# First item of the pipeline: k product behind q's, squares ahead of cross-attention copies, second group's residual behind the turns of k

**Profiler page.** One profiled execution on the slowest core, in us unless ns is written; L12 is line 12 of the kernel. 1 busy time (PEld: TensorE's weight loads), 2 busy tenths in 40 slices (PEclk: granted clock), 3 DMA queues, 4 the chain that ended last, 5 costly groups with the idle time before them and its releaser, 6 DMA issues.

```text
span 369.9 us, 9059 instructions
## 1 busy us (share of the span) xinstructions
PE 349.1 (94%) x3038; PEld 230.6 (62%) x3038; DVE 293.2 (79%) x1173; ACT 308.7 (83%) x910; POOL 207.7 (56%) x222
## 2 busy tenths in 40 slices
PE   5987698998989999999999999999999998999997
PEld 5775375676766466755665576657665675476655
DVE  3667987997999779986998699959995998686263
ACT  2466679999979899999999899989998998899651
POOL 1675757667756647664776377627771776173100
PEclk9899989999999999999999999999999999999999
DMA  7900000000000000000000000000000000000001
GB/s 233 347 37 1 0 3 3 0 3 3 2 1 3 2 0 3 3 0 2 3 0 2 3 1 2 3 2 2 2 1 2 3 2 3 28 2 2 30 2 57
DMA packets 2691, 7.31 MB, mean 20 GB/s; under 512 B 429, under 2 KB 925, under 8 KB 2645
## 3 DMA queue, kind: packets, MB, share of 16 engines
q1 hardware_dynamic: 1845, 4.41, 3.5%
q10 hardware_dynamic: 720, 1.99, 1.6%
q0 software_dynamic: 80, 0.33, 0.3%
HBM read 5.68 MB, written 1.05 MB: 18 GB/s over the span
## 4 chain that ended last, share of the span: by engine, by line
PE 59%; DVE 17%; ACT 9%; issue 3%; DVEq 0%; ACTq 0%
PE ps L416 16%; PE ps L690 6%; PE ps L663 6%; PE ps L722 6%; PE ps L715 6%; PE ps L591 5%; DVE pp L1192 4%; PE ps L626 4%; PE ps L592 4%; ACT pp L946 4%; DVE cs L1173 2%; DVE sn L1176 2%; DVE ss L1184 1%; PE ps L610 1%; DVE shared L1161 1%
## 5 line engine op out<-in xcount | busy, mean ns | idle before, releaser
L416 PE MATMUL ps<-wqkv_raw,xs 128*128 128x512 f32 x192 | 101.8, 632 | 2.4 <-DVE sn L1176 2.4
L946 ACT ACTIVATE pp<-pp,nm 128x128 f32<-128x128 f32 x256 | 99.0, 394 | 0.1
L351 POOL TENSOR_TENSOR cs<-cs,sn 128x512 f32<-128x512 f32 x64 | 81.5, 1274 | 7.9 <-DVE sn L1176 7.3
L344 POOL TENSOR_TENSOR pp<-pp,pri 128x512 f32<-128x512 f32 x64 | 66.3, 1040 | 17.0 <-DVE pri L1199 16.2
L1192 DVE CUSTOM_DVE_ANT_0 pp<-ps,tb,rr 128x128 f32<-128x128 f32 x256 | 74.4, 347 | 0.5
L363 POOL TENSOR_SCALAR ssc<-ss 128x16 f32<-128x16 f32 x32 | 7.8, 244 | 91.7 <-DVE ss L1184 91.7
L1173 DVE TENSOR_TENSOR cs<-ps,ctab 128x512 f32<-128x512 f32 x64 | 43.8, 685 | 8.0 <-ACT sqr L865 7.9
L946 ACT ACTIVATION_READ_ACCUMULATOR pp<-pp,nm 128x1 f32 x256 | 49.5, 193 | 0.0
L416 PEld LDWEIGHTS ps<-wqkv_raw,xs 128*128 128x128 f32 x192 | 31.5, 191 | 28.0 <-issue 23.7
L1184 DVE TENSOR_REDUCE ss<-sqr 128x16 f32<-128x1024 f32 x32 | 38.5, 1203 | 10.9 <-ACT sqr L865 10.9
L690 PEld LDWEIGHTS ps<-rT 64*128 64x128 f32 x512 | 31.2, 187 | 23.5 <-issue 23.5
(11 more groups left out here) (143 smaller groups left out, 565.4 us busy)
## 6 DMA issues: line engine op xcount, KB each, us to landing
wqkv_raw<-in_wqkv_dram SPq DMA_DIRECT2D x2, 768.0 KB, 15.7
out_dram<-shared SPq DMA_DIRECT2D x3, 256.0 KB, 2.3
w_raw<-in_w_dram ACTq DMA_DIRECT2D x1, 682.0 KB, 9.0
xt<-in_x_dram SPq DMA_DIRECT2D x2, 256.0 KB, 6.9
wo_raw<-in_wo_dram ACTq DMA_DIRECT2D x1, 512.0 KB, 11.0
xt<-in_x_dram SPq DMA_DIRECT2D x1, 512.0 KB, 12.6
w_raw<-in_w_dram ACTq DMA_DIRECT2D x1, 384.0 KB, 14.5
ct<-in_ctx_dram SPq DMA_DIRECT2D x2, 180.0 KB, 8.1
```

Source lines behind the costliest of these rows:

```text
L344: T(pp[m.j][:, a, :, :], pp[m.j][:, a, :, :], pri[m.j][:, a * 4:a * 4 + 4].unsqueeze(2).to_broadcast([128, PAIRS, 128]), ALU.mult).then_in ...
L351: T(cs[m.j][:, part], cs[m.j][:, part], sn[m.j][:, part], ALU.add).then_inc((aq_done, ak_done)[s], 1)
L416: mm(ps[:, bank, :], xs[:, m.b, 0:N], wqkv_raw[:, m.layer, part * INNER:(part + 1) * INNER], start=True, stop=True).then_inc((q_ps, k_ps, ...
L946: A(pp[m.j][:, a, c, :], pp[m.j][:, a, c, :], ACT.Exp, bias=nm[m.j][:, a * 4 + c:a * 4 + c + 1], scale=-1.0, accum_out=psum_[m.j][:, a * 4 ...
```

**Starting point.**

- time, median of 3 runs: 372.02 us (371.24 to 372.96)
- profiled execution: 371.68 us, its span 369.9 us
- PE busy: 349.1 us (94%)
- ACT busy: 308.7 us (83%)
- DVE busy: 293.2 us (79%)
- POOL busy: 207.7 us (56%)

**Task.**

```python
x = x + tanh(g_xattn) * cross_attention(layernorm(x), ctx_768)   # 16 x 128 x 128, context 16 x 120 x 96
# _L0_ffn_ref on layernorm(x), two layers, each:
h = shift_token(x)
q, k, v = split(h @ wqkv)                     # 8 heads of 64
q = l2norm(q) * qs; k = l2norm(k) * ksc
q, k = rotary_xpos(q, k)
...
x = x + local_attention(q, k, v) @ wo
# shift, layernorm, gated gelu hidden layer, residual
x = x + tanh(g_ffn) * that
```

**Modification.** In step -5 TensorE runs item 0's k product directly behind its q product, ahead of the second group's probability transposes. ScalarE squares item 0's q ahead of the copy of the third group's transposed tokens (`tokens_out(2)`), and in step -4 its k ahead of the copy of the second group's transposed probabilities (`probs_out(1)`). VectorE runs the second group's residual behind item 0's turns of k instead of ahead of them. All other steps keep their order.

```diff
@@ -761,6 +761,8 @@
                     tokens_T(g)
                 if on(5):
                     project_q(at(5), n)
+                if n == -5:
+                    project_k(at(5), n)
                 if (G := in_step(n, 6)) is not None:
                     hidden(G, 0, n)
                 if (g := x_at(n, 10)) is not None:
@@ -787,7 +789,7 @@
                     hidden(G, 2, n)
                 if n == -2:
                     last_weights()
-                if on(5):
+                if on(5) and n > -5:
                     project_k(at(5), n)
                 if (G := in_step(n, 6)) is not None:
                     back(G, 0)
@@ -990,6 +992,8 @@
                     weights_out(at(0))
                 if (G := in_step(n, 7)) is not None:
                     chunk(G, 1)
+                if n == -4:
+                    squares(at(4), 1)
                 if (g := x_at(n, 8)) is not None:
                     probs_out(g)
                 if (G := in_step(n, 7)) is not None:
@@ -999,7 +1003,7 @@
                     context_affine(g)
                 if n == -7:
                     w1_out(1)
-                if on(4):
+                if on(4) and n > -4:
                     squares(at(4), 1)
                 if (g := x_at(n, 7)) is not None:
                     norm_out(g)
@@ -1017,6 +1021,8 @@
                     norms(g)
                 if on(3):
                     rows_out(at(3))
+                if n == -5:
+                    squares(at(5), 0)
                 if (g := x_at(n, 13)) is not None:
                     tokens_out(g)
                 if on(0):
@@ -1303,7 +1309,7 @@
                     maxima_(at(3), 1)
                 if on(2):
                     inverse(at(2), 0)
-                if (g := x_at(n, 9)) is not None:
+                if (g := x_at(n, 9)) is not None and g != 1:
                     residual(g)
                 if on(3):
                     maxima_(at(3), 0)
@@ -1311,6 +1317,8 @@
                     maxima(g)
                 if on(5):
                     turns(at(5), 1)
+                if n == -5:
+                    residual(1)
                 if (G := in_step(n, 6)) is not None:
                     update(G)
                 if n == 4:
```

**Effect.** Change in run time: +0.39%.

The changed kernel takes 373.14 us (median of 21 executions, 370.75 to 375.93), the kernel before 372.41 us (21 executions, 369.92 to 373.98): ratio 1.0039, 95% interval 1.002 to 1.0057. The medians lie 0.73 us apart and the means (373.44 and 372.08 us) 1.36 us; by the ratio, taken over all executions, the change costs about 1.45 us (0.0039 x 372.02), where 0.5 us less was forecast. The profiled execution of the changed kernel took 374.33 us, its span 372.5 us (before 371.68 and 369.9 us).

The account below looks back on a forecast made before the run. TensorE was taken as the limit over the whole kernel, with VectorE setting the pace at 31 to 40 us, where the change acts. Turns 0.47 us sooner, about 0.5 us reaching the end: 372.02 - 0.5 = 371.5 us, range 370.3 to 372.4.

Parts of the forecast that it names:

- ScalarE's square of q can start sooner and with it VectorE's turns: First item: ScalarE's square of q can start at 32.87 instead of 33.34 us, VectorE's turns of q 0.47 us sooner.
- the k product fits the idle stretch: First item's k product runs at about 32.1 instead of 34.08 us, its square done before the reduce needs it.
- the later copies are hidden: Cross-attention copies come about 0.6 us later, hidden because the 1.12 us residual now stands behind the turns of k.
- VectorE's full run behind it moves up by the same 0.47 us: Behind the first item's turns of q, from about 33.6 us: VectorE's nearly full run comes 0.47 us sooner.
- Later the order is unchanged, so the shift passes through: Rest of the kernel: about 0.5 us of the earlier start reaches the end, 372.02 - 0.5 = 371.5 us.
- The way to slower that was named: Later copies hold up the cross-attention's chain, the low-clock stretch grows: about 373.2 us; slower by over 0.5% had chance 0.05.

**Why the prediction was wrong.**

The forecast was 0.5 us less; measured were about 1.45 us more (ratio 1.0039; the medians, 373.14 and 372.41 us, lie 0.73 us apart), and 1.2 us more when the changed kernel was measured again on another occasion (1.0033). A change of 0.39% is within the half percent that had been given a chance of 0.83, but it has the other sign, and 373.14 us lies above the range of 370.3 to 372.4 us.

**The main cause.** GpSimd's scaling of the second item's k (1.04 us) now begins between the third and fourth of VectorE's scalings that make the second cross-attention group's result, and the fourth waits for it: 1.07 us instead of 0.34. TensorE's transposes of that result come 0.66 us later. With nothing added to the changed kernel but a wait that holds GpSimd's scaling back until the four are done, it took 371.14 us where the kernel before took 371.20 (ratio 0.9995, 0.9972 to 1.0018): the whole loss is gone. With the residual's move alone, on the kernel before, the four scalings took 3.01 us as in the changed kernel; with the product and squares moved and the residual left in its place they took 2.28 us as before. These two executions carry no low clock behind 16 us, and from the third group's token transposes, which stand ahead of the change, to the end of the span the one with the residual's move alone is 0.81 us longer, as much as its transposes come later (0.80 us): the delay reaches the end whole. It is not all of the measured loss, though what there is beyond it went away with it in the run with the wait. Executions of equal mean clock are 1.0 us longer with the change (372.28 against 371.31 us); the 0.3 us above the 0.66 are not accounted for, as an equal mean does not put the stretches of low clock at the same places.

**Right: ScalarE's square of q can start sooner and with it VectorE's turns.** Counted from the third group's token transposes the turns of q started 0.49 us sooner, forecast 0.47.

**Right: the k product fits the idle stretch, and the later copies are hidden.** The moved product and squares without the residual's move took 371.24 us, before 371.20 (ratio 1.0001, 0.9981 to 1.0021).

**Wrong: "VectorE's full run behind it moves up by the same 0.47 us".** The prediction let all of VectorE's work behind the turns of q come sooner by as much as the turns. The reduce of the squares came only 0.06 us sooner. For the same reason the second item's k product, forecast 1.6 us sooner, came 1.10 us sooner (38.76 - 31.10 against 39.34 - 30.58 us), and the turns of q behind it 0.06 us sooner instead of about 0.5 (39.66 - 31.10 against 39.20 - 30.58 us). Between the turns and the reduce stands a tiny operation, a factor of 128x4 elements; it started sooner, but GpSimd was in the middle of adding a bias (1.27 us), and the factor ended with it both times: 0.41 us long before, 0.89 us in the changed kernel. I took VectorE's durations from the kernel before as if they were its own work; there the four factors of this kind took from 0.23 to 0.55 us, for the same 128x4 elements. With GpSimd held back there as well as at the scaling of k, the factor took 0.23 us, the transposes came 0.72 us sooner than before, and the kernel took 371.53 us against 372.26 (ratio 0.9979, 0.9953 to 1.0005), a likely gain and not a certain one.

The Trainium skill, "SBUF — State Buffer", section "Who interferes with whom", says of VectorE and GpSimd that in VectorE's two-port modes "Whoever issues first gets the shared pair for the whole instruction; the other **fully blocks**". It counts `tensor_scalar`, the operation of the factor and of the scalings, among those that can enter such a mode. The trace agrees with the blocking (ends 36.39 and 36.37 us, 47.37 and 47.28 us); the mode itself stands in no row. The same section of the Trainium skill says that `tensor_reduce` never contends on trn2; here too the trace agrees: with GpSimd held back at both places the reduce (start 35.01 us) took 1.21 us, within its usual 1.19 to 1.22, though GpSimd's 1.27 us addition ran beside it from 35.24 us.

**Wrong: "Later the order is unchanged, so the shift passes through".** This step carried the 0.5 us to the end of the kernel, and it is where the sign went wrong. The order on each engine is unchanged, but not the order between engines that no semaphore ties. With the residual behind the turns TensorE's products for the second and third items run sooner, and ScalarE's lengths of the second item, which GpSimd's scaling of k waits for, came 0.54 us sooner (45.54 - 31.10 against 45.56 - 30.58 us), while the four scalings started only 0.08 us sooner. GpSimd's idle time between its rotation and its scaling of k shrank from 0.67 to 0.21 us, and the last two of VectorE's scalings, which run behind the end of that rotation, no longer both fitted into it. The profile before showed the coincidence: the fourth scaling ended at about 46.19 us, GpSimd's scaling began at 46.25 us.

**The way to slower that was named** was that the later copies hold up the cross-attention and the stretch at the low clock grows, at about 373.2 us. That the measured 373.14 us is near this price is luck. The copies had no part: the late scaling came with the residual's move alone and stayed away with the product and the squares moved alone. Whether the low clock has a part stays open. On one chip the mean granted clock was 0.9878 with the change (12 executions) and 0.9886 without (29), a difference of 0.0008 with a standard error of about 0.0013. Over its two measurements 1 of 33 executions of the changed kernel reached 0.995, of the kernel before 19 of 64 on the two chips where its clocks are on record, which speaks for some part, though these are not from one chip. In the first measurement the changed kernel's mean was 0.9869, and for the kernel before the clocks of its 21 executions are not on record, so how much of those 1.45 us is clock stays open too.

That a stretch of low clock is worth more than a microsecond can be read from one pair of traces. The profiled execution of the kernel before was granted 0.59 and 0.55 between 52 and 56 us, the one with the product and squares moved alone 1.00. From the token transposes to the second group's result transposes they took nearly the same (15.66 and 15.59 us), but to the end of the span 369.9 - 30.58 = 339.32 us and 369.3 - 31.50 = 337.80 us, 1.52 us apart. And with five unread products in TensorE's idle gap, and the late scaling as it was, the mean clock rose to 0.9920 and the ratio was 0.9992 (0.9969 to 1.0014) instead of 1.0033 (1.0007 to 1.006).

**What to carry to other kernels.**

A VectorE instruction that ends at the same moment as a GpSimd instruction and is longer than its twins has probably waited for it, as here, although the profile counts it as busy and names no wait; take its own duration from the shortest twin before summing, and look at what GpSimd does where the instruction will land. When a change moves some engines by half a microsecond and others not, check the pairs that only just miss each other; a semaphore that puts the longer GpSimd operation behind the short VectorE ones (here the 1.04 us scaling behind the four) took the whole loss away here (371.14 against 371.20 us), as GpSimd had time to spare.

**What the runs showed of the hardware.**

- The wait between VectorE and GpSimd stands inside the instruction's duration: the 128x4 factor took 0.23, 0.41 or 0.89 us, the 128x128 scaling 0.34, 1.07 or 1.30 us, and in each long case it ended with GpSimd's operation, within 0.1 us. Reciprocals (0.17 us), the reduces of the squares from SBUF (1.19 to 1.22 us) and the turns, which read PSUM (0.66 to 0.69 us), kept their times beside GpSimd.
- An unread product of 128 columns in float32 is two records; ten records took 1.28 us and 24 took 2.84 us, about 0.12 us each.
- The mean granted clock of whole executions of one kernel came in steps (0.982, 0.986, 0.991, 0.995), and a step was worth 0.8 to 1.5 us: 373.63, 372.81, 371.31 and 370.52 us for the kernel before. Most of its spread from execution to execution (370.32 to 373.91 us) is this.
- With five unread products ahead of the transposes all 12 executions had a mean clock of 0.991 or above, without them 6 of 12.
- One stretch of low clock (0.59 and 0.55 between 52 and 56 us) went with 1.52 us more from the token transposes to the end of the span.
